# The last group of the second attention goes by halves, with the last steps written out by hand

### What does this kernel compute?

```python
x = x + tanh(g_xattn[1]) * xattn(layernorm(x), ctx, ctx)   # 16 heads, softmax, weights clipped at 1e-12 and renormed
# quantised layer, row by row of layernorm(x):
amax = max(abs(x2d), axis=-1, keepdims=True)
x_scale = maximum(amax, 1e-6) / 127.0
x_q = clip(round(x2d / x_scale), -128, 127).astype(int8)
acc = dot_general(x_q, weight_q)
x = x + tanh(g_ffn[1]) * (acc * x_scale * weight_scale + bias)
```

### What was edited?

The last group (samples 28 to 31) is cut into two chunks of two samples, numbers 7 and 8; chunks 0 to 6 are the groups of before. Each group stage takes its size from the chunk. The common loop ends with the last sample (on VectorE one step before), and what follows is written out for each engine in an order of its own; on VectorE the quantising of group 5 thereby moves from the last sample's step to behind its clipped weights. For the last chunk the addition to x, the normalising and the finishing are done on VectorE and not on GpSimd. On TensorE the banks of the scores take the later stages.

```diff
-            FIRST, LAST, EARLY = -18, NB + 16, 18
+            FIRST, EARLY = -18, 18
+            SPLIT, CHUNKS = NG - 1, NG + 1
+            def chunk(g):
+                return range(g * GB, (g + 1) * GB) if g < SPLIT else range(SPLIT * GB + (g - SPLIT) * GB // 2,
+                                                                          SPLIT * GB + (g - SPLIT + 1) * GB // 2)
...
+            for n, at in enumerate((("t2", 30), ("t3", 30), ("t0", 31), ("t1", 31), ("mix", 30), ("t2", 31), ("t3", 31), ("mix", 31))):
+                bank_of[at] = (turn + n) % 4
+            for n, at in enumerate((("out", 7), ("tx", 6), ("tx", 7), ("out", 8), ("tq", 5), ("mu", 5), ("tx", 8), ("tq", 6), ("mu", 6),
+                                    ("tq", 7), ("mu", 7), ("tq", 8), ("mu", 8))):
+                bank_of[at] = 4 + n % 4
...
             def sp(sp):
-                for g in range(NG):
+                for g in range(CHUNKS):
                     sp.wait_ge(finished, g + 1)
...
 # TensorE, behind the loop
+                transpose_weights(NB - 2, 2)
+                transpose_weights(NB - 2, 3)
+                transpose_weights(NB - 1, 0)
+                project_out(7)
+                transpose_weights(NB - 1, 1)
+                transpose_x(6)
+                mix(NB - 2)
+                transpose_weights(NB - 1, 2)
+                transpose_weights(NB - 1, 3)
+                transpose_x(7)
+                mix(NB - 1)
+                project_out(8)
+                transpose_steps(5)
+                multiply(5)
+                transpose_x(8)
...
 # ScalarE, behind the loop
+                gate_out(7)
+                copy_x(6)
+                invert_sums(NB - 2)
+                row_root(6)
+                copy_x(7)
+                invert_sums(NB - 1)
+                row_root(7)
+                gate_out(8)
+                copy_steps(5)
+                copy_x(8)
+                row_root(8)
+                copy_steps(6)
...
+                def add_out(g):
+                    dve.wait_ge(added, g)
+                    dve.wait_ge(gated, g + 1)
+                    dve.tensor_tensor(chunked(xres, g), chunked(xres, g), update[g % 2][:, 0:len(chunk(g)) * S], ALU.add).then_inc(added, 1)
...
 # VectorE, behind the loop
-                for step in range(LAST):
+                for step in range(NB - 1):
...
+                clip_weights(NB - 3, 2)
+                clip_weights(NB - 3, 3)
+                row_maxima(NB - 1, 1)
+                clip_weights(NB - 2, 0)
+                invert(NB - 1, 0)
+                divide_mix(NB - 3)
+                clip_weights(NB - 2, 1)
+                clip_weights(NB - 2, 2)
+                clip_weights(NB - 2, 3)
+                invert(NB - 1, 1)
+                clip_weights(NB - 1, 0)
+                clip_weights(NB - 1, 1)
+                row_stats(6)
+                divide_mix(NB - 2)
+                clip_weights(NB - 1, 2)
+                clip_weights(NB - 1, 3)
+                row_scale(5)
+                quantise(5)
+                row_stats(7)
+                divide_mix(NB - 1)
+                row_amax(6)
+                row_scale(6)
+                rescale(5)
+                add_out(8)
+                quantise(6)
+                row_stats(8)
+                row_amax(7)
+                row_scale(7)
+                normalise_rows(8)
+                rescale(6)
+                quantise(7)
+                row_amax(8)
+                row_scale(8)
+                quantise(8)
+                rescale(7)
+                rescale(8)
+                finish(8)
...
 # GpSimd, behind the loop
+                add_out(7)
+                bias_x(5)
+                normalise_rows(6)
+                bias_x(6)
+                row_scales_by_weight(5)
+                normalise_rows(7)
+                finish(5)
+                bias_x(7)
+                row_scales_by_weight(6)
+                finish(6)
+                bias_x(8)
+                row_scales_by_weight(7)
+                row_scales_by_weight(8)
+                finish(7)
```

More of the change, by code:

```diff
@@ L1543, in second_attention, with columns, chunked, opening_chunk @@
             before = 2 * NG
-            FIRST, LAST, EARLY = -18, NB + 16, 18
+            FIRST, EARLY = -18, 18
[3 more added lines that the diff above has]
+                                                                          SPLIT * GB + (g - SPLIT + 1) * GB // 2)
+            def columns(g):
+                return slice((chunk(g)[0] % GB) * S, (chunk(g)[0] % GB + len(chunk(g))) * S)
+            def chunked(t, g):
+                return t[:, chunk(g)[0]:chunk(g)[-1] + 1, :].rearrange("p b s -> p (b s)")
+            def opening_chunk(stage):
+                def run(b, *more):
+                    if 0 <= b < SPLIT * GB and b % GB == 0:
+                        stage(b // GB, *more)
+                return run
             ROTATING = (("t2", 2, 1), ("out", 6, GB), ("mean", -6, GB), ("t3", 2, 1), ("tx", 9, GB), ("mu", 14, GB), ("t0", 1, 1),
@@ L1549, in second_attention @@
             bank_of, turn = {}, 0
-            for step in range(FIRST, LAST):
+            for step in range(FIRST, NB):
                 for stage, lag, every in ROTATING:
@@ L1570, in sp @@
             def sp(sp):
-                for g in range(NG):
+                for g in range(CHUNKS):
                     sp.wait_ge(finished, g + 1)
[L1573 to L1576, removed]
+                    sp.dma_start(dram["out"][chunk(g)[0]:chunk(g)[-1] + 1].rearrange("b s d -> s b d"),
+                                 result[g % 2][:, 0:len(chunk(g)), :]).then_inc(stored[g % 2], 16)
+                sp.wait_ge(stored[0], 16 * (CHUNKS // 2 + 1))
+                sp.wait_ge(stored[1], 16 * (CHUNKS // 2))
             def pe(pe):
@@ L1662, in mix @@
                     mm.then_inc(mixed, 1)
-                @each(NB)
-                @opening
                 def project_out(g):
+                    cols = columns(g)
                     banks.fill(pe, bank_of["out", g], (gated, g + 1))
[L1668 to L1672, removed]
+                    pe.wait_ge(mix_made, chunk(g)[-1] + 1)
+                    pe.matmul(bank("out", g)[:, 0:len(chunk(g)) * S], w_o[:, :], mixedT[chunk(g)[0] // GB % 2][:, cols], start=True,
+                              stop=True).then_inc(out_made, 1)
                 def transpose_x(g):
@@ L1676, in transpose_x @@
                     pe.wait_ge(added, g + 1)
-                    for n in range(GB):
-                        tr = pe.transpose(psum[:, i, n * S:(n + 1) * S], xres[:, g * GB + n, :], ident)
+                    for n, b in enumerate(chunk(g)):
+                        tr = pe.transpose(psum[:, i, n * S:(n + 1) * S], xres[:, b, :], ident)
                     tr.then_inc(x_turned, 1)
-                @each(NB)
-                @opening
                 def transpose_steps(g):
@@ L1685, in transpose_steps @@
                     pe.wait_ge(quantised, 3 * g + STEPPED)
-                    for n in range(GB):
+                    for n in range(len(chunk(g))):
                         tr = pe.transpose(bank("tq", g)[:, n * D // 2:(n + 1) * D // 2].bitcast(BF16), steps[g % 2][:, n, :], ident_bf[:, :])
                     tr.then_inc(steps_turned, 1)
-                @each(NB)
-                @opening
                 def multiply(g):
@@ L1713, in pe @@
                 variance(GB)
-                for step in range(LAST):
+                for step in range(NB):
                     scores(step, 0)
                     transpose_weights(step - 2, 2)
-                    project_out(step - 6)
+                    opening_chunk(project_out)(step - 6)
                     mean(step + 6)
                     transpose_weights(step - 2, 3)
-                    transpose_x(step - 9)
+                    opening_chunk(transpose_x)(step - 9)
                     scores(step, 1)
-                    multiply(step - 14)
+                    opening_chunk(multiply)(step - 14)
                     transpose_weights(step - 1, 0)
-                    transpose_steps(step - 13)
+                    opening_chunk(transpose_steps)(step - 13)
                     project_q(step + 1)
@@ L1730, in pe @@
                     project_v(step + 2)
+                for i in (4, 6):
+                    banks.free[i + 1] = banks.free[i]
+                transpose_weights(NB - 2, 2)
[13 more added lines that the diff above has]
+                transpose_x(8)
+                transpose_steps(6)
+                multiply(6)
+                transpose_steps(7)
+                multiply(7)
+                transpose_steps(8)
+                multiply(8)
             def act(act):
@@ L1803, in gate_out @@
                         act.wait_ge(added, g - 1)
-                    act.activation(update[g % 2][:, :], bank("out", g), ACT.Identity, bias=gated_b_o[:, :],
+                    n = len(chunk(g)) * S
```

(104 more changed lines are left out.)

9 lines of the change are left out of this document (3 added, 6 removed).

### What did one profiled run look like?

How to read it: one execution, slowest core, us unless ns; L and a number is a source line. 1 busy time by engine, 2 the same in 40 slices (tenths; PEclk the granted TensorE clock), 3 DMA queues, 4 the chain that set the end, 5 groups by cost and what they waited for, 6 DMA issues and landing times. The chain is left out here.

```text
span 3371.5 us, 130959 instructions
## 1 busy us (share of the span) xinstructions
PE 3245.5 (96%) x56386; PEld 2055.7 (61%) x56386; DVE 2946.2 (87%) x3343; ACT 2374.1 (70%) x4283; POOL 2641.7 (78%) x1408
## 2 busy tenths in 40 slices
PE   8988999999999999999999999999999999988996
PEld 5555666666666666666666666666666666654554
DVE  6889989999999999999998999899999899955887
ACT  5875677767676677776776767677777767757985
POOL 1229988888888888888888888888888888853676
PEclk8999999999999999999999999999999999999998
DMA  2002333433333444334434333433334343340000
GB/s 95 2 1 66 123 112 114 123 119 115 117 114 112 125 127 121 110 108 120 127 115 121 115 113 117 126 116 115 115 122 125 111 119 110 115 152 1 2 11 17
DMA packets 229189, 336.06 MB, mean 100 GB/s; under 512 B 39046, under 2 KB 151044, under 8 KB 228228
## 3 DMA queue, kind: packets, MB, share of 16 engines
q1 hardware_dynamic: 228612, 327.68, 32.1%
HBM read 124.14 MB, written 102.76 MB: 67 GB/s over the span
## 5 line engine op out<-in xcount | busy, mean ns | idle before, releaser
L820 PE MATMUL psum<-w_qkv,f_xs 128*128 128x512 f32 x2304 | 1075.6, 602 | 10.9 <-DVE f_times_sin L1234 9.5
L1415 POOL TENSOR_TENSOR f_rotated<-f_times_cos,f_times_sin 128x1024 f32<-128x1024 f32 x384 | 909.4, 2368 | 3.7 <-DVE f_times_sin L1234 3.7
L1423 POOL TENSOR_TENSOR f_rotated<-f_rotated,f_rnorm 128x1024 f32<-128x1024 f32 x384 | 723.3, 1905 | 29.8 <-POOL f_rotated L1415 2.2
L820 PEld LDWEIGHTS psum<-w_qkv,f_xs 128*128 128x128 f32 x2304 | 407.3, 190 | 392.9 <-issue 368.2
L1042 ACT ACTIVATE f_squares<-psum 128x1024 f32<-128x1024 f32 x384 | 393.4, 1024 | 335.3 <-PE psum L820 334.0
L1407 POOL TENSOR_TENSOR f_probs<-f_probs,f_rowsum 128x1024 f32<-128x1024 f32 x192 | 365.6, 1904 | 312.8 <-DVE f_rowsum L1275 312.8
L1233 DVE TENSOR_TENSOR f_times_cos<-psum,rot 128x1024 f32<-128x1024 f32 x384 | 469.7, 1223 | 118.8 <-ACT f_squares L1042 114.6
L1062 ACT COPY f_qkT<-psum 128x1024 f32<-128x1024 f32 x384 | 369.8, 1013 | 210.6 <-PE psum L830 210.6
L1234 DVE TENSOR_TENSOR f_times_sin<-psum,rot 128x1024 f32<-128x1024 f32 x384 | 465.9, 1213 | 0.0
L1241 DVE TENSOR_REDUCE f_sumsq<-f_squares 128x16 f32<-128x1024 f32 x384 | 463.4, 1209 | 0.0
L830 PEld LDWEIGHTS psum<-consts,f_rotated 128*128 128x128 f32 x3072 | 348.2, 141 | 93.0 <-issue 84.4
(11 more groups left out here) (175 smaller groups left out, 5182.7 us busy)
## 6 DMA issues: line engine op xcount, KB each, us to landing
f_v_moved<-f_v SPq DMA_DIRECT2D x768, 128.0 KB
turned_blocks<-w_qkv SPq DMA_DIRECT2D x192, 512.0 KB, 3.0
f_probsT<-turned_blocks SPq DMA_DIRECT2D x768, 128.0 KB, 2.8
w_qkv<-in_l_wqkv SPq DMA_DIRECT2D x18, 512.0 KB, 4.4
w_o<-in_l_wo SPq DMA_DIRECT2D x6, 512.0 KB, 4.8
w_qkv<-in_ctxT SPq DMA_DIRECT2D x1, 2048.0 KB, 8.2
out<-x_f_result SPq DMA_DIRECT2D x8, 256.0 KB, 2.2
w<-in_l_w SPq DMA_DIRECT2D x6, 341.0 KB
```

Of the source, the lines that this page charges most:

```text
L820: mm = pe.matmul(pairs[i][:, j * BANK:(j + 1) * BANK], xs[g % 2][:, u % GB, :], w_qkv[:, part * INNER + j * BANK:part * INNER + (j + 1) * ...
L1415: pool.tensor_tensor(rotated[u % 2][:, part].rearrange("p h (s d) -> p s h d", s=2), halves(times_cos[part][:, :]), halves(times_sin[part] ...
L1423: pool.tensor_tensor(rt, rt, rnorm[u % 2][:, part * H:(part + 1) * H].unsqueeze(2).broadcast_to([P, H, HD]), ALU.mult).then_inc(normalised ...
```

### What were the times without the change?

| what | value |
|---|---|
| median of three runs | 3371.02 us (3361.69 to 3371.06) |
| the profiled execution | 3373.3 us, its span 3371.5 us |
| mean granted clock of TensorE | 0.985 |
| busy share: PE, DVE, ACT, POOL | 96%, 87%, 70%, 78% |
| last slice of 40: PE, DVE, ACT, POOL, granted clock (tenths) | 6, 7, 5, 6, 8 |
| output transfers | 8 of 256 KB, median 2.2 us from issue to landing |

### What was expected?

VectorE and GpSimd, working in program order, were taken to bound the kernel's end: projection at about 3342.8 plus 20.1 us instead of 25.9 ends near 3362.9, 8.6 us off the span; forecast 3362 us, range 3356 to 3367.

### Faster or slower?

Run time stayed within half a per cent, down by 0.31%.

The changed kernel takes 3357.9 us (median of 20 runs) against 3368.89 us for the kernel before (20 runs). One execution of each took more than twice as long (9273.05 and 7702.68 us); taken without these two, the ratio is 0.9969, with a 95% interval of 0.996 to 0.9978. That is about 10.4 us of 3368.89, with an interval of 7 to 13.

The account below looks back on a forecast made before the run.

Parts of the forecast that it names:

- Ahead of the last output projection: From the last sample's start to that projection: it starts at about 3342.8 against 3345.59, 2.8 us won.
- the 0.3% bound: Whole kernel: faster by over 0.3% (under 3360.9 us) 0.40, within 0.3% 0.57, slower 0.03.
- the earlier mixing: Last sample: alone it would give 6 us, but quantising set ahead of the last division leaves 2.8 us.
- the quantising of group 5 holds back the last reciprocal: VectorE, middle of the last sample, before the change: GpSimd's last weight scaling waits 2.38 us for that reciprocal.
- Behind the projection: From the last output projection to the span's end: 20.1 us instead of 25.9, an end near 3362.9.
- the end of the addition: Behind the projection's start: projection, gate, rescaling of group 5 ahead on VectorE, and addition take 3.7 us.
- quantising group 6: VectorE, behind the last output projection: 3.4 us, still standing ahead of the last statistics.
- ScalarE's root: Link behind the last statistics, ahead of normalising: 1.1 us.
- the last quantising: Last half, behind the last row maxima and scales: 1.8 us.
- Quantising the first half: Behind the rescaling of group 6, ahead of the last row maxima and scales: 2.0 us.
- normalising on VectorE: Link behind the root in the tail: 1.0 us; GpSimd needed 3.12 us for four samples before.
- The slower side: Tail: alternating short VectorE and GpSimd work, halves costing whole groups, adds some 3 us, to 3374 us; chance of slower 0.03.

### Why was the prediction nearly right, and where it was not?

**The main cause.** The hand-written orders behind the last sample carry most of the gain. From the last sample's first row maxima on VectorE to the end, the kernel before took 46.8 us, the changed one 35.9, and a kernel with the new orders alone, the last group whole and all of its late stages on GpSimd, 39.1: 7.8 of 10.9 us. The orders include the order in which TensorE's PSUM banks are given out; that was not tried apart. Halving adds 1.7 us when VectorE does the last stages (37.6 us whole, 35.9 in halves) and 3.9 when GpSimd does (39.1 and 35.2). VectorE in GpSimd's place wins 1.5 us with the whole group and loses 0.7 with halves.

The two parts work in different places. Ahead of the last output projection the orders alone win 5.4 us (20.9 to 15.5), and halving gives 1.3 of them back (16.9). Behind it the orders alone win 2.4 (25.9 to 23.5), and halving with VectorE 4.5 more (19.0). No run has the halves in the old orders, so what they would win there is not shown. These are differences of single traces; of whole times, the orders alone measured 0.9983 of the kernel before (0.9967 to 1.0) and the full change 0.9969 (0.996 to 0.9978).

**The size.** Forecast was 3362 us from 3371.02, 9.0 us less; the measured ratio of 0.9969 (0.996 to 0.9978) is 10.4 us less, at medians of 3357.9 and 3368.89 us. It lies just past the 0.3% bound; the forecast gave 0.40 to that side and 0.57 to the inside. The interval holds both.

**Ahead of the last output projection** the forecast had it start at 3342.8 instead of 3345.59; it started at 3341.26. Measured from the maxima the gain was 4.1 us and not 2.8. The forecast gave the earlier mixing 6 us and took 3.2 of them back for group 5's quantising, which now stands ahead of the last division. Both sizes were off, in opposite directions. The last mixing came 5.2 us earlier (12.6 us behind the maxima instead of 17.8). The way from there to the projection grew by only 1.1 (4.2 us instead of 3.1): row scales and quantising took 3.4 us (3336.86 to 3340.26), but ran beside that mixing, and the reciprocals of its sums were ready at 3339.67, while the division came at 3340.85, behind the first half's statistics. The quantising was that short because four samples were scaled in 1.07 us.

**That the quantising of group 5 holds back the last reciprocal**, for which GpSimd's last weight scaling waits, was the forecast's mechanism. The quantising was in the way, but in the kernel before another wait ended last. This is the chain of work that ended last there (start, us, what); L1978 is the quantising, L1929 the clipping of weights, L1656 and L1660 the two halves of a mixing, L1642 the turning of weights:

```profile
3330.25 2.46 DVE x_f_cen L1978 x4
...
3333.74 0.68 DVE x_probsT L1929
...
3334.53 1.16 DVE x_probsT L1929 x2
...
3335.78 1.93 PE psum L1656 x32
3337.72 1.71 PE psum L1660 x32
3339.42 1.66 PE psum L1642 x8
...
3341.72 0.69 DVE x_probsT L1929
...
3342.50 1.08 PE psum L1656 x32
```

It goes from the quantising through the clippings of sample 30, which stood behind it, into that sample's mixing, and only then to the turning and clipping of the last weights and the last mixing. GpSimd's scaling had ended at 3336.51, while these weights were turned from 3339.35. With the new orders kept and only this quantising put back, the stretch was 39.7 us, 3.8 longer; GpSimd waited 3.58 us for the reciprocal, and the mixing of sample 30 came 12.8 us behind the maxima instead of 8.4. But taken alone the move did little: in the kernel before it won 0.9 us one step later (46.0 us), and with it set behind the last clipping, and the turning of steps on TensorE behind the last mixing, the stretch grew to 47.7 us. In both, VectorE waited 1.90 us at the reciprocal with ready clippings of the sample before behind it, TensorE idled 2.37 us, and half of a mixing took 1.93 us and not 1.08; in the second also ScalarE's copy stood ahead of the last logarithm. The forecast did not name these links. Which of the new order's other moves is worth most was not separated.

**The clock** was not in the forecast, which had VectorE and GpSimd bound the end and not TensorE. In the kernel before TensorE waited 3.0 us (3330.85 to 3333.88) for VectorE's division of sample 29, which also stood behind the quantising, and in the three microseconds from 3336.67 its granted clock was 0.50, the lower of its two levels (1.2 GHz). The mixing of sample 30, which stands in the chain above, lasted 3.6 us (3335.78 to 3339.42); in the changed kernel the clock was 1.00 up to the last output projection, and it lasted 2.0 (3332.78 to 3334.74). So up to 1.6 us of the 4.1 may be the clock; no run changes it apart from the order. The Trainium skill, "TensorE: Matmul & The Clock Gate", Part 1, says that the throttled clock is the default and activity releases it. The trace agrees: in all of these kernels slow mixings came only behind idle times of TensorE of 2.4 to 3.0 us.

**Behind the projection** 20.1 us were forecast, and 19.0 measured. Most terms held: 3.4 us to the end of the addition (forecast 3.7), 3.3 for quantising group 6 (3.4), 0.8 normalising (1.0). ScalarE's root took 0.6 (1.1), the last quantising 1.4 (1.8), and 2.2 passed from the end of finishing to the end of the span (2.7; the last transfer is half as large). Quantising the first half took 2.5 us instead of 2.0, its scaling beside GpSimd's finishing of group 6.

**Which part of the change wins what** the forecast left open, but its sum took normalising on VectorE at 1.0 us as a gain. With halves it was none: with the addition, normalising and finishing back on GpSimd the stretch was 35.2 us. VectorE came to the addition 2.9 us behind the projection's start, with a rescaling ahead of it, and GpSimd after 2.1; and with GpSimd at its normalising, VectorE quantised group 6 in 2.0 us instead of 3.4.

**The slower side**, short alternating work on both engines getting in its own way, did not come about: no run with the new orders was longer than 39.7 us.

### What carries over to other kernels?

Where a software pipeline runs out (its drain), each engine's order decides. The order of the full loop was wrong there in this kernel, by 7.8 us of 46.8. Write the drain out for all engines together, with work that frees others (a reciprocal that another engine waits for, a clipping that TensorE waits for) ahead of work that nobody waits for soon. Moving one such piece alone can do little or harm (0.9 us won in one run, 0.9 lost in another), since a third engine's order may hold it; so judge a reordering as a whole, and take parts out of the finished order to see what each is worth. Ahead of giving a link to a faster engine, look at that engine's queue.

### What did the runs show of the hardware?

The time of VectorE's work from SBUF (the memory on the chip that all engines share) to SBUF went with what GpSimd was doing. Scaling four 128x128 tiles took 1.07 us beside GpSimd's TENSOR_SCALAR (normalising) and 3.45 us beside its TENSOR_TENSOR. These are VectorE's and GpSimd's lines of the kernel after, then GpSimd's of the kernel before, from their timelines:

```profile
3337.75 3.43 POOL L2164 TENSOR_SCALAR x_f_cen<-x_f_xt,x_f_meanvar,x_f_rstd 128x128 f32<-128x128 f32 x4
...
3338.05 1.07 DVE L2026 TENSOR_SCALAR x_f_cen<-x_f_cen,x_f_inv 128x128 f32<-128x128 f32 x4
```

```profile
3349.96 1.27 POOL L2093 TENSOR_TENSOR x_f_result<-x_f_result,x_f_xt_biased 128x512 f32<-128x512 f32 x1
...
3351.18 1.05 POOL L2074 TENSOR_TENSOR x_f_scales<-x_f_amax,f_w_scale 128x512 f32<-128x512 f32 x1
...
3352.18 1.27 POOL L2085 TENSOR_TENSOR x_f_xt_biased<-x_f_xt,f_bias 128x512 f32<-128x512 f32 x1
```

VectorE's 3.45 us in the kernel before start at 3350.28; it runs on past the end of GpSimd's TENSOR_TENSOR (3353.45) by 0.28 us only. GpSimd's own four took 3.43 us in the kernel after and, with little VectorE work beside them, 3.12 in the kernel before. With the last group whole, one cast of 128x512 on VectorE took 1.37 us beside two TENSOR_TENSOR of GpSimd, and another 0.43 with GpSimd idle. VectorE's clipping, which reads PSUM, was hardly touched: two in 1.24 us beside GpSimd's weight scaling, one alone in 0.68. The Trainium skill, "GPSIMD Engine Reference", Specifications, has GpSimd's SBUF interfaces shared with VectorE, with contention for VectorE instructions in a mode that uses two ports or with two SBUF inputs. The long cases agree with that, though no run shows in which mode VectorE ran; the 1.07 us beside a TENSOR_SCALAR of GpSimd does not fit contention with every instruction of GpSimd.
